# Down-weight sums moved to ScalarE in the projections, and longer normalization hops in the first tile

## What was changed

The 48 chunks of all three weight matrices are summed by ScalarE beside the q and k projections, three in every four tiles. VectorE's 16 sums of down weights, their loads, and the extra `WS` matmul are left out of the first tile; the 48 ternary chunks are spread over its steps with 2.5 quiet steps between two. Each duo has a `Way`, the steps at which its hops are placed: duos 0 to 6 have the `MS` matmul 20 steps after their end and the result 13 steps behind that, duo 7 has 18 and 8, all others 12 and 8 as before. For that, odd duos of the first tile put their difference into `rtmp[0]` and not into `ua`. The first output projection starts 28 steps after the end of the first tile, which were 22.

```diff
+Way = namedtuple("Way", "sums rec rows use ms store load root spread result")
+WAY = [Way(3, 6, 8, 12, 20, 2, 4, 7, 9, 13)] * 7 + [Way(3, 6, 8, 12, 18, 1, 2, 4, 5, 8)]
+WAY += [Way(2, 4, 6, 9, 12, 1, 2, 4, 5, 8)] * (NQT * NDUO - 8)
...
         if kind == "MS":
-            return duo_end(f) + 12
-        if kind == "WS":
-            return 113
+            return duo_end(f) + WAY[f].ms
         if kind == "O":
+            last = WAY[8 * f + 7]
+            first = 128 * (f + 1) + last.ms + last.result + 2
             if key[2] or not f:
-                return 128 * (f + 1) + 22 + key[2]
+                return first + key[2]
...
+    u_of = lambda dd: rtmp[0] if dd < 8 and dd % 2 else ua
...
-    def wpiece(n):
-        if n < 32:
-            return "tern", n
-        return ("sum", n) if n < 48 else ("tern", n - 16)
...
     def wstep(n):
-        return quiet[2 * n] if n < 48 else late[15 * (n - 48) // 8]
+        return quiet[5 * n // 2]
+
+
+    sum_at = lambda c: 4 * (c // 3) + c % 3 + 1
...
-                if s == e + 2:
+                if s == e + way.sums:
...
-                elif s == e + 4:
+                elif s == e + way.rec:
...
-                elif s == e + 6:
+                elif s == e + way.rows:
...
-            if m % 2 and 3 <= m < 59:
-                load_sum((m + 5) // 2)
+            for c in range(4, NWC):
+                if m == sum_at(c - 4) + 2:
+                    load_sum(c)
...
             if dd:
-
-                g.wait_ge(sm("attn_set"), dd)
                 g.wait_ge(sm("sqn_set"), dd)
+            if dd >= 2:
+
+                g.wait_ge(sm("attn_set"), dd - 1 if dd <= 8 else dd)
...
-        g.wait_ge(sm("wsum_act"), 32)
+        g.wait_ge(sm("wsum_act"), NWC)
         load_w(0)
         load_w(1)
...
-            dd = (s - 9 - 16) // 16
-            if s == duo_end(dd) + 9 and 0 <= dd < 32:
-                normalize(dd)
+            for dd in range(NQT * NDUO):
+                if s == duo_end(dd) + WAY[dd].use:
+                    normalize(dd)
...
-            if m % 2:
-                c = m // 2
+            if m % 4:
+                c = 3 * (m // 4) + m % 4 - 1
                 s_.wait_ge(sm(f"wsx_in{c % 4}"), 16 * (c // 4 + 1))
                 s_.activation(wsx[c % 4], wsx[c % 4], AF.Abs, accum_out=wsp[:, c:c + 1]).then_inc(sm("wsum_act"), 1)
...
-            if kind == "sum":
-                v.reduce_sum(wsp[:, c:c + 1], x[:], axis=AX.X, apply_absolute_value=True).then_inc(sm("w_used"), 1)
-                return
...
-        v.wait_ge(sm("wsum_act"), 32)
-        weight_sums(0)
-        weight_scales(0)
+        weight_scales()
```

More of the change, by code:

```diff
@@ L1 @@
 import math
+from collections import namedtuple
 from contextlib import ExitStack
@@ L121 @@
 duo_end = lambda dd: 16 * dd + 16
+Way = namedtuple("Way", "sums rec rows use ms store load root spread result")
+WAY = [Way(3, 6, 8, 12, 20, 2, 4, 7, 9, 13)] * 7 + [Way(3, 6, 8, 12, 18, 1, 2, 4, 5, 8)]
+WAY += [Way(2, 4, 6, 9, 12, 1, 2, 4, 5, 8)] * (NQT * NDUO - 8)
 def _schedule():
     fill, done = {}, {}
-    ms, ws = [("MS", dd) for dd in range(NQT * NDUO)], [("WS", 1)]
+    ms = [("MS", dd) for dd in range(NQT * NDUO)]
     chain, stream = [], []
@@ L143, in due @@
         if kind == "MS":
-            return duo_end(f) + 12
-        if kind == "WS":
-            return 113
+            return duo_end(f) + WAY[f].ms
         if kind == "O":
+            last = WAY[8 * f + 7]
+            first = 128 * (f + 1) + last.ms + last.result + 2
             if key[2] or not f:
-                return 128 * (f + 1) + 22 + key[2]
+                return first + key[2]
             rounded = after(("SC", f - 1), 13)
-            return rounded and max(128 * (f + 1) + 22, rounded)
+            return rounded and max(first, rounded)
         if kind == "M":
@@ L169, in _schedule @@
     s, used, credit = 0, 0, 0.0
-    while ms or ws or chain or stream:
+    while ms or chain or stream:
         pick = None
-        for line in (ms, ws, chain, stream):
+        for line in (ms, chain, stream):
             if line and due(line[0]) is not None and due(line[0]) <= s:
@@ L391, in fread @@
         return {"M": sm("mean_set"), "E": sm("var_set"), "T": sm("m1_set"), "S": sm("s1_set"), "A": sm("a_set"),
-                "TP": sm("mp_set"), "SC": sm("sc_set"), "DB": sm("d_set"), "MS": sm("ms_set"),
-                "WS": sm("sw_set")}[kind], f + 1
-    def wpiece(n):
-        if n < 32:
-            return "tern", n
-        return ("sum", n) if n < 48 else ("tern", n - 16)
+                "TP": sm("mp_set"), "SC": sm("sc_set"), "DB": sm("d_set"), "MS": sm("ms_set")}[kind], f + 1
     quiet = [s for s in range(4, 150) if s % 8 != 7]
-    late = [s for s in quiet if s >= 115]
     def wstep(n):
-        return quiet[2 * n] if n < 48 else late[15 * (n - 48) // 8]
+        return quiet[5 * n // 2]
+    sum_at = lambda c: 4 * (c // 3) + c % 3 + 1
     def wchunk_src(c):
@@ L482, in hop @@
             for dd in range(max(0, s // 16 - 4), min(32, s // 16)):
-                i, e, ms = dd % 2, duo_end(dd), done[("MS", dd)]
-                if s == e + 2:
+                i, e, ms, way = dd % 2, duo_end(dd), done[("MS", dd)], WAY[dd]
+                if s == e + way.sums:
                     y.wait_ge(sm("z_stored0"), 16 * (dd + 1))
@@ L499, in hop @@
                                     bass.AP(dr["rscr"], 4096 * i + 1024 * r, [[0, 64], [1, 1024]])).then_inc(sm("ratio_in"), 16)
-                elif s == ms + 1:
+                elif s == ms + way.store:
                     y.wait_ge(sm("ms_set"), dd + 1)
@@ L503, in hop @@
                                 bass.AP(msS, 0, [[64 * QT, 2], [1, QT]])).then_inc(sm("ms_stored"), 16)
-                elif s == ms + 2:
+                elif s == ms + way.load:
                     y.wait_ge(sm("ms_stored"), 16 * (dd + 1))
                     y.dma_start(mt[:], bass.AP(dr["mscr"], 4096 * i, [[8, 128], [1, 8]])).then_inc(sm("mt_in"), 16)
-                elif s == ms + 4:
+                elif s == ms + way.root:
                     y.wait_ge(sm("y_set"), dd + 1)
                     y.dma_start(bass.AP(dr["yscr"], 4096 * i, [[8, 128], [1, 8]]), yt[:]).then_inc(sm("y_stored"), 16)
-                elif s == ms + 5:
+                elif s == ms + way.spread:
                     y.wait_ge(sm("y_stored"), 16 * (dd + 1))
@@ L613, in load_sum @@
                 g.wait_ge(sm("wsum_act"), c - 3)
-            g.dma_start(wsx[c % 4], wchunk_src(c)).then_inc(sm(f"wsx_in{c % 4}"), 16)
+            g.dma_start(wsx[c % 4] if c < 32 else wsx[c % 4].rearrange("p (i c) -> p i c", i=4),
+                        wchunk_src(c)).then_inc(sm(f"wsx_in{c % 4}"), 16)
         for c in range(4):
@@ L627, in pool_program @@
             g.tensor_tensor(qo[m % 4][:], t1r[m % 2][:], t2r[m % 2][:], ALU.add).then_inc(sm("qo_set"), 1)
-            if m % 2 and 3 <= m < 59:
-                load_sum((m + 5) // 2)
+            for c in range(4, NWC):
+                if m == sum_at(c - 4) + 2:
+                    load_sum(c)
         def normalize(dd):
-            step = sm("norm_pool")
+            step, u = sm("norm_pool"), u_of(dd)
             g.wait_ge(sm("ratio_in"), 32 * (dd + 1))
@@ L635, in normalize @@
             if dd:
-                g.wait_ge(sm("attn_set"), dd)
                 g.wait_ge(sm("sqn_set"), dd)
+            if dd >= 2:
+                g.wait_ge(sm("attn_set"), dd - 1 if dd <= 8 else dd)
             for pl in range(2):
                 w, rows, cols = Ww[(2 * dd + pl) % 4], slice(64 * pl, 64 * (pl + 1)), slice(QT * pl, QT * (pl + 1))
-                g.tensor_tensor(ua[rows, :], w[0:64, :], rAB[0:64, cols], ALU.mult)
+                g.tensor_tensor(u[rows, :], w[0:64, :], rAB[0:64, cols], ALU.mult)
                 g.tensor_tensor(ub[rows, :], w[64:128, :], rAB[64:128, cols], ALU.mult).then_inc(sm("ratio_used"), 1)
             g.wait_ge(sm("ratio_used"), 2 * dd + 2)
-            g.tensor_tensor(ua[:], ua[:], ub[:], ALU.subtract).then_inc(step, 1)
+            g.tensor_tensor(u[:], u[:], ub[:], ALU.subtract).then_inc(step, 1)
             g.wait_ge(step, dd + 1)
@@ L647, in normalize @@
                 g.wait_ge(sm("ms_mm"), dd)
-            g.tensor_tensor(sqn[:], ua[:], ua[:], ALU.mult).then_inc(sm("sqn_set"), 1)
+            g.tensor_tensor(sqn[:], u[:], u[:], ALU.mult).then_inc(sm("sqn_set"), 1)
         def load_w(n):
@@ L652, in load_w @@
                 g.wait_ge(sm("w_used"), n - 1)
-            c = wpiece(n)[1]
-            g.dma_start(wfp[n % 2][:] if c < 32 else wfp[n % 2][:].rearrange("p (i c) -> p i c", i=4),
-                        wchunk_src(c)).then_inc(sm(f"w_in{n % 2}"), 16)
+            g.dma_start(wfp[n % 2][:] if n < 32 else wfp[n % 2][:].rearrange("p (i c) -> p i c", i=4),
+                        wchunk_src(n)).then_inc(sm(f"w_in{n % 2}"), 16)
         def store_w(n):
-            c = wpiece(n)[1]
             g.wait_ge(sm("w_used"), n + 1)
```

(56 more changed lines are left out.)

## The computation

```python
def _weight_quant(w):
    scale = 1.0 / jnp.clip(jnp.mean(jnp.abs(w)), 1e-05)
    wq = jnp.clip(jnp.round(w * scale), -1.0, 1.0) / scale
...
probs = softmax(q @ k.T)                       # per head, 2048 x 2048
w = probs[:, :, 0] - lam * probs[:, :, 1]
attn = w @ v
rms = rsqrt(mean(attn * attn, axis=-1) + EPS)
attn = attn * rms * subln_g * (1.0 - LAMBDA_INIT)
x = x + ga * (attn @ Wo)
h = layernorm(x) * (1 + cb) + sb
x = x + gb * bitlinear(silu(bitlinear(h, w_gate)) * bitlinear(h, w_up), w_down)
```

## Baseline

| | before |
|---|---|
| time, median of 3 runs | 2447.32 us (2443.81 to 2461.01) |
| profiled execution, its own time | 2453.54 us |
| its span, slowest core (core 6) | 2452.4 us |
| PE busy / DVE busy / ACT busy / POOL busy | 1911.1 / 1454.9 / 1375.5 / 574.8 us |
| DMA moved | 319.95 MB, mean 130 GB/s |
| q and k projections | about 211 to 388 us |
| first tile (first exponential to the first output projection) | about 400 to 890 us |

### One profiled run, no edit

The page is one execution under the profiler, slowest core; times in us unless marked ns, Lnnn a source line. Parts: engine busy times, 40 slices in busy tenths (PEclk is TensorE's granted clock), DMA queues, the critical chain, the costliest instruction groups (busy, mean ns, idle before and its releaser), DMA issues.

```text
span 2452.4 us, 36819 instructions; the slowest of 8 cores (2426.2 to 2452.4 us)
## 1 busy us (share of the span) xinstructions
PE 1911.1 (78%) x10793; PEld 647.4 (26%) x10952; DVE 1454.9 (59%) x2533; ACT 1375.5 (56%) x1519; POOL 574.8 (23%) x546
## 2 busy tenths in 40 slices
PE   2557896975568776889899789988988999496968
PEld 1123331211111121333223223332332333142423
DVE  3343786455536566666653766656365666668882
ACT  2233566876667655777777578776766777000100
POOL 3132562333333321112211112212111131300000
PEclk8778995556655576999989899998999999697979
DMA  9849886566677852333235323232542322251203
GB/s 195 168 71 225 269 275 208 183 203 211 193 224 226 217 158 58 88 103 89 56 104 154 92 71 106 89 71 70 150 115 69 98 86 63 48 184 39 77 1 112
DMA packets 174751, 319.95 MB, mean 130 GB/s; under 512 B 52380, under 2 KB 89500, under 8 KB 166112
## 3 DMA queue, kind: packets, MB, share of 16 engines
q0 software_dynamic: 55344, 190.86, 27.8%
q1 hardware_dynamic: 119216, 126.73, 19.1%
HBM read 301.77 MB, written 43.01 MB: 141 GB/s over the span
## 4 chain that ended last, share of the span: by engine, by line
PE 39%; DMA 19%; DVE 17%; issue 12%; ACT 5%; POOL 4%; SPq 2%; DVEq 1%; ACTq 0%; POOLq 0%
PE pm L860 7%; PE pv L860 6%; PE pv L837 5%; PE pb L824 4%; PE pz L840 3%; DMA wfp<-wd 3%; PE pm L874 3%; PE pv L874 2%; DMA zt<-zscr 2%; ACT eB L1027 2%; DMA wmb<-wmod 2%; PE pv L749 2%; DMA zscr<-zs 2%; DMA qd<-qo 1%; POOL ua L641 1%
## 5 line engine op out<-in xcount | busy, mean ns | idle before, releaser
L1025 ACT ACTIVATE eA<-pb,mneg 128x1024 bf16<-128x1024 f32 x512 | 572.3, 1118 | 453.6 <-PE pb L824 452.8
L1027 ACT ACTIVATE eB<-pb,mneg 128x1024 bf16<-128x1024 f32 x512 | 569.3, 1112 | 0.0
L837 PE MATMUL pv<-eA,vv 128*64 128x512 bf16 x1024 | 383.5, 463 | 105.6 <-POOL sqn L648 90.4
L824 PE MATMUL pb<-qq,kk 32*128 32x512 bf16 x2048 | 320.2, 441 | 97.4 <-ACT eB L1027 77.5
L838 PE MATMUL pv<-eB,vv 128*64 128x512 bf16 x1024 | 384.1, 463 | 0.0
L860 PE MATMUL pv<-xqt,wob 128*128 128x512 bf16 x985 | 246.8, 384 | 33.1 <-DVE xqt L1370 24.6
L860 PE MATMUL pm<-xqt,wob 128*128 128x512 bf16 x985 | 242.3, 379 | 16.4 <-DVE prod L1394 6.7
L840 PE MATMUL pz<-eA,c_o 128*32 128x512 bf16 x1024 | 234.1, 451 | 0.0
L840 PE MATMUL pz<-eB,c_o 128*32 128x512 bf16 x1024 | 233.9, 450 | 0.0
L641 POOL TENSOR_TENSOR ua<-Ww,rAB 64x512 f32<-64x512 f32 x64 | 111.1, 1736 | 520.5 <-DMA rAB<-rscr 518.0
L1046 ACT ACTIVATE th<-gs 128x512 f32<-128x512 f32 x128 | 80.9, 632 | 258.2 <-DVE gs L1383 258.0
(11 more groups left out here) (213 smaller groups left out, 2701.6 us busy)
## 6 DMA issues: line engine op xcount, KB each, us to landing
wfp<-wd POOLq DMA_DIRECT2D x32, 1024.0 KB, 7.7
xt<-wg POOLq DMA_DIRECT2D x16, 1024.0 KB, 11.3
xt<-wu POOLq DMA_DIRECT2D x16, 1024.0 KB, 7.2
kk<-kd SPq DMA_DIRECT2D x128, 128.0 KB, 3.1
wfp<-wg POOLq DMA_DIRECT2D x16, 1024.0 KB, 7.1
vv<-vd SPq DMA_DIRECT2D x64, 256.0 KB, 3.7
rAB<-rscr SPq DMA_DIRECT2D x64, 256.0 KB, 4.2
wfp<-wu POOLq DMA_DIRECT2D x16, 1024.0 KB, 8.4
```

The lines of the kernel that those rows point to most:

```text
L824: ins = t.matmul(b[:, 512 * h:512 * (h + 1)], k[r:r + 32, ks], q[r:r + 32, :], start=True, stop=True, tile_position=(r, 0))
L837: t.matmul(pv0[0:64, :], va, a[:, hs], start=first, stop=last, tile_position=(0, 0))
L1025: s_.activation(eA[s % 2][:], pb0[:], AF.Exp, scale=float(SCAL), bias=mneg[:, 2 * p:2 * p + 1]).then_inc(sm("exp_a"), 1)
L1027: s_.activation(eB[s % 2][:], pb1[:], AF.Exp, scale=float(SCAL), bias=mneg[:, 2 * p + 1:2 * p + 2]).then_inc(sm("exp_b"), 1)
```

## Measured

Faster: a run takes 0.77% less time than it did.

The kernel takes 2430.13 us (median of 11 runs, 2422.4 to 2454.49) where the kernel before takes 2450.91 us (11 runs). The ratio is 0.9923, with a 95% interval of 0.9900 to 0.9946: about 19 us faster, between 13 and 25. The profiled executions lie further apart, 2453.5 and 2422.4 us, because that of the change is the fastest of its runs: its eight cores had a mean span of 2410.7 us, where the mean over its eleven runs was 2417.6.

The account below looks back on a forecast made before the run. The prediction took waits, not an engine, to bound the first query tile, and the DMA to set the projections' price. Its terms, -80 + 30 = -50 us, led from 2447 to 2397 us, range 2350 to 2440.

Parts of the forecast that it names:

- 30 us for the projections: Projections: 16.8 MB more DMA would take 63 us at 268 GB/s; emptier stage start and end absorb about half, 30 charged.
- 2.7 us a step, 410 us for 152 steps: First query tile: with most of the sqn wait gone, a step takes about 2.7 us, 410 us for 152 steps.
- A gain of 80 us: First query tile: about 152 steps fall from 490 us, 3.2 us each, to 410 us.
- The later start of the output projection should disappear in slack: Later tiles: their slack should hide the later start of the first output projection; no time charged.
- Most of the wait for the squares goes: First query tile: most of TensorE's 78.9 us wait for the squares of the normalization should go.
- Then the chunk loads through two buffers and the low clock hold the step: First query tile, once the sqn wait is mostly gone: these two hold the step at about 2.7 us.
- The way to the other side: Projections pay 63 us, first tile stays near 3.0 us a step (gain 34 us): 2476 us; slower had chance 0.08.

## Afterwards

### Why the prediction was wrong in its sum

**The main cause of the measured outcome.** The change is worth 19 us because a gain of 63 us in the first tile is paid for, nearly half, in the projections. There the first exponential of the attention moved from 397.6 to 427.1 us, since 48 and not 32 loads of 1 MB pass beside the projections and the DMA is full. In a window of 50 us its busy share went from 0.84 at 268 GB/s to 0.98 at 307 GB/s, and ScalarE, which sums the chunks in order, stood idle 33.0 us a core for chunks that had not landed (0.5 us before). With the sums cut to 8 of 2048 columns and all loads kept the first exponential still came at 434.9 us; with the sums kept and the loads ended early, the projections' tiles went back to the pace of before as soon as the loads stopped. So it is the loads and not ScalarE's 33 us of added sums.

The prediction said 2397 us, a gain of 50; its range up to 2440 us holds the measured 2430.13, but the ratio of 0.9923 falls within the 1% to which it gave a chance of 0.16.

**"30 us for the projections": right in size, in part by luck.** It measured 29.5 us. That the DMA, already 84% busy, and not ScalarE would set the price was right. But half of the 63 us was to be absorbed by the emptier start and end of the stage, and the start was not emptier: from 211 to 250 us the DMA's share was 1.08 in the kernel before and 1.09 with the change, at 209 and 212 GB/s, and the first eight tiles took 43 and not 35 us. What absorbed the rest was the idle sixth of the middle: an estimate from the two rates gives 39 GB/s more over about 150 us, 6 of the 16.8 MB.

**"2.7 us a step, 410 us for 152 steps": right.** The mean of the cores measured 414.6 us, 2.73 us a step.

**"A gain of 80 us": the term that failed.** It measured 68 us at step 152 and 57 us by the end of the kernel, for two reasons. The first is the base. It was 490 us, read from the slowest core's trace alone; the mean of the eight cores was 483.0 us. So the gain at step 152 was 483.0 - 414.6 = 68 us and not 80 (7 us from the base, 5 us from the step of 2.73).

**"The later start of the output projection should disappear in slack": wrong, and the second reason.** The prediction put this at nothing without a row. From step 152 to the end the change took 11.4 us more than the kernel before (1569.0 against 1557.6 us). The gain of 68 us shrank to 57 us. The static schedule starts the first output projection 7 steps later, at 157 and not 150, and ends at step 681 and not 678. The six kernels measured with the late start took 1539.7 to 1552.2 us from step 160 to the end; the two with the early one, the kernel before and the one with the sums moved alone, took 1533.5 and 1529.7 us. Part of this is only that the projection's own matmuls now fall behind the mark: 5.2 of the 11.4 us lie between steps 152 and 160. That the start alone makes the difference was not isolated by a run of its own.

The sum of the core means is thus -68 + 11 + 30 = -27 us where the forecast had -80 + 30 = -50 us. The timed medians show 19 to 21 us; the profiled execution of the change, 2422.4 us, was the fastest of its eleven, and its cores' mean span lay 7 us below that of all its runs.

**"Most of the wait for the squares goes": right, and most of the gain lies there.** It fell from 78.7 to 15.7 us a core. Up to step 104 the tile gained 44 us, and TensorE's waits for the squares and for the k, q and v loads fell there from 47.1 to 0.5 us. But the longer hops by themselves did not bring it (they give a chain 33 steps for 20, and not twice the steps). With them alone the wait for the squares fell to 21.8 us, and the kernel stayed where it was (ratio 1.0003): inside the tile TensorE waited 52.1 us, and not 0, for the k, q and v loads, which SP issues in order behind hops that wait for VectorE, and of the 13 us gained in 160 steps 12 were given back behind them. With the sums moved alone, the ternary chunks wider apart and the hops as before, the ratio was 1.0004: 30 us gained in the first 160 steps, 35 us lost in the projections. Only both together gave 63 us. How much of it the wider spacing of the chunks gives, and how much the moved sums, no run shows.

**"Then the chunk loads through two buffers and the low clock hold the step": right for the loads, at the end of the tile; argued for the clock.** With half of the ternary loads left out the first 160 steps took 416.1 us and not 443.9, all of it after step 104. Before that step halving the loads gained nothing: a step takes 2.52 us, with TensorE busy 51 to 58 of each 60 us at a granted clock of 0.53 to 0.72, between its two levels of 1.2 and 2.4 GHz; no run changed the clock or the number of weight buffers. With a third buffer for k, q and v, which took their wait inside the tile from 20.9 us to 0, the wait for the squares rose from 15.7 to 35.9 us and the time stayed (ratio 0.9911).

**The way to the other side** that was named, the projections paying the full 63 us and the tile staying near 3.0 us a step, did not come: 29.5 us and 2.73 us a step.

### What to carry to other kernels

A wait that leaves one line of the trace has gone only when the stage is shorter by it; where engines work through static orders, look for the same lateness at the next place that depends on it, above all at loads issued by a queue that also waits for results. Before work is moved into a stage with idle engines, look at that stage's DMA share: here ScalarE took 33 us of sums for nothing, and the loads that feed them cost 30 us. Take the base of a gain from all cores, not from the slowest one's trace, and do not count on slack for a step that starts later unless rows show the slack.

### What the runs showed of the hardware

With all eight cores loading weights in chunks of 1 MB, a core's DMA was full at about 300 to 320 GB/s: its share stood at 0.94 to 1.01 in the windows of 296 to 318 GB/s shown here, while 268 GB/s had a share of 0.84. The highest 50 us, on another core of the change, had 335 GB/s. A full share is no sign of such a rate: from 211 to 250 us it was 1.08 and 1.09 at 209 and 212 GB/s; why was not looked into. The Trainium skill, DMA: Bandwidth & Descriptors, Specifications, gives a limit of about 358 GB/s for a core's part of the HBM; no stretch shown here came to it, with loads of 1 MB beside stores of 128 KB, so for such a mix the measured 300 to 320 GB/s decide.

An addition to ScalarE of 16 sums of 2.08 us each, in a stage where it was 65% busy and the DMA full, cost nothing measurable: with the sums nearly removed the first exponential came no earlier (434.9 us, against 427.1 us with them).
